# Layer-norm statistics of the first norm: arithmetic on one row instead of on columns

## What was changed

The columns are no longer computed first. The router matmuls run without anything between them; meanwhile the mean, the variance and 1/std are computed on the rows `srow`, `qrow` of 2048 elements on one partition, as the second layer norm already does. The finished bfloat16 rows are turned into columns by bfloat16 matmuls, and broadcast. The first block of `xn` is normalized ahead of copying out the logits. The 128x128 identity, its load, and the two DMAs that brought columns back into rows are gone.

```diff
-                w("tensor", "dv", t_stats_ev)
-                for tc in range(NT):
-                    mm(bank(4)[:, tc:tc + 1], srow[0:1, 128 * tc:128 * (tc + 1)],
-                       ones_c_f[0:1, 0:1], start=True, stop=True)
...
-                dve("tensor_scalar_mul", dsc[:], bank(4)[:, 0:NT], 1.0 / D, inc=False)
...
-                dve("reciprocal", r_c[:], v0c[:], inc=False)
-                dve("tensor_copy", rb_c[:], r_c[:], inc=False)
...
                 for h in range(HC):
-                    if h == 2:
...
-                        dma("d1", drow[0:1, :], bpool2[0:16, 0, 0:128])
-                        t_rows_dma = dma("d1", crow[0:1, :], bpool2[0:16, 0, 128:256])
-                    if h == 4:
...
                     for tb in range(TB):
...
                 t_rt_pe = c["pe"]
+                dve("tensor_scalar_mul", crow[:], srow[:], 1.0 / D, inc=False)
+                t_mu1 = dve("tensor_scalar_mul", drow[:], qrow[:], 1.0 / D)
+                w("scalar", "dv", t_mu1)
+                w("scalar", "gp", t_const_gp)
+                t_mu2 = act("activation", qrow[:], crow[:], AF.Square)
+                w("vector", "ac", t_mu2)
+                t_var = dve("tensor_tensor", srow[:], drow[:], qrow[:], ALU.subtract)
+                w("scalar", "dv", t_var)
+                t_sd = act("activation", qrow[:], srow[:], AF.Sqrt, bias=eps_sb[0:1, 0:1])
+                w("vector", "ac", t_sd)
+                dve("reciprocal", srow[:], qrow[:], inc=False)
+                t_r_bf = dve("tensor_copy", drow[:], srow[:])
+                w("tensor", "dv", t_r_bf)
+                for tc in range(NT):
+                    mm(bank(4)[:, tc:tc + 1], drow[0:1, 128 * tc:128 * (tc + 1)],
+                       ones_b[0:1, 0:1], start=True, stop=True)
+                for tc in range(NT):
+                    mm(bank(4)[:, NT + tc:NT + tc + 1], crow[0:1, 128 * tc:128 * (tc + 1)],
+                       ones_b[0:1, 0:1], start=True, stop=True, inc=(tc == NT - 1))
+                t_cols_pe = c["pe"]
+                dve("tensor_mul", qrow[:], crow[:], drow[:], inc=False)
+                w("vector", "pe", t_cols_pe)
+                t_rows = dve("tensor_scalar_mul", crow[:], qrow[:], -1.0)
+                dve("tensor_copy", r_c[:], bank(4)[:, 0:NT], inc=False)
+                t_cols_ev = dve("tensor_scalar", nmu_c[:], bank(4)[:, NT:2 * NT],
+                                -1.0, None, op0=ALU.mult)
+
+                t_reps_toks = []
+                for which, rowsrc in ((0, drow), (1, crow)):
+                    for tb in range(TB):
...
+                xn_tb(0)
                 w("vector", "pe", t_rt_pe)
                 for tb in range(TB):
                     dve("tensor_copy", lgt_f[:, 512 * tb:512 * (tb + 1)],
...
+                for tb in range(1, TB):
+                    xn_tb(tb)
```

More of the change, by code:

```diff
@@ L70, in build_nc @@
         ident_bf = sb("ident_bf", [8, 8], BF16)
-        ident_b128 = sb("ident_b128", [128, 128], BF16)
-        rb_c = sb("rb_c", [128, NT], BF16)
-        nmb_c = sb("nmb_c", [128, NT], BF16)
         ones_b = sb("ones_b", [128, 512], BF16)
@@ L214, in program @@
                 dma("d2", ltri_sb[:], ltri)
-                dma("d2", ident_b128[:], ident)
                 t_ltri = dma("d2", ident_bf[:], ident[0:8, 0:8])
@@ L278, in program @@
                              wr_hi[:].rearrange("p c e -> p (c e)"), ALU.subtract)
-                w("tensor", "dv", t_stats_ev)
-                for tc in range(NT):
-                    mm(bank(4)[:, tc:tc + 1], srow[0:1, 128 * tc:128 * (tc + 1)],
-                       ones_c_f[0:1, 0:1], start=True, stop=True)
-                for tc in range(NT):
-                    mm(bank(4)[:, NT + tc:NT + tc + 1], qrow[0:1, 128 * tc:128 * (tc + 1)],
-                       ones_c_f[0:1, 0:1], start=True, stop=True, inc=(tc == NT - 1))
@@ L286, in program @@
-                t_cols_pe = c["pe"]
-                w("vector", "pe", t_cols_pe)
-                dve("tensor_scalar_mul", dsc[:], bank(4)[:, 0:NT], 1.0 / D, inc=False)
[L290 to L295, removed]
@@ L296, in program @@
-                w("scalar", "dv", t_cvar)
-                t_csd = act("activation", v0c[:], w1c[:], AF.Sqrt, bias=eps_sb[:, 0:1])
-                w("vector", "ac", t_csd)
-                dve("reciprocal", r_c[:], v0c[:], inc=False)
-                dve("tensor_copy", rb_c[:], r_c[:], inc=False)
-                dve("tensor_scalar_mul", nmu_c[:], dsc[:], -1.0, inc=False)
-                dve("tensor_tensor", w1c[:], dsc[:], r_c[:], ALU.mult, inc=False)
-                t_colmath = dve("tensor_scalar_mul", nmb_c[:], w1c[:], -1.0)
@@ L305, in program @@
                 w("tensor", "dv", t_wrlo)
                 w("tensor", "d2", t_wrhi)
-                t_rows_dma = None
-                t_reps_toks = []
                 for h in range(HC):
-                    if h == 2:
[L311 to L321, removed]
-                        dma("d1", drow[0:1, :], bpool2[0:16, 0, 0:128])
-                        t_rows_dma = dma("d1", crow[0:1, :], bpool2[0:16, 0, 128:256])
-                    if h == 4:
[L325 to L338, removed]
@@ new lines, in program @@
+                t_cols_pe = c["pe"]
[8 more added lines that the diff above has]
+                    for tb in range(TB):
+                        if which == 1 and tb == 0:
+                            w("tensor", "dv", t_rows)
+                        if t_reps_toks:
+                            w("tensor", "dv", t_reps_toks[-1])
+                        mm(bank(7)[:, :], ones_b[0:1, 0:128],
+                           rowsrc[0:1, 512 * tb:512 * (tb + 1)], start=True, stop=True,
+                           inc=True)
+                        tk = c["pe"]
+                        w("vector", "pe", tk)
+                        t_reps_toks.append(dve("tensor_copy",
+                                               reps[:, which, 512 * tb:512 * (tb + 1)],
+                                               bank(7)[:, :]))
@@ L351, in program, with xn_tb @@
                 lgt_lo = bpool1[0:8, 1, :]
+                t_xn_tb = []
+                w("vector", "dv", t_reps)
+                def xn_tb(tb):
+                    sl = slice(512 * tb, 512 * (tb + 1))
+                    for h in range(HC):
+                        dve("tensor_tensor", tmpb[:, :], xhi[:, h, sl],
+                            reps[:, 0, sl], ALU.mult, inc=False)
+                        dve("tensor_tensor", xn[:, h, sl], tmpb[:, :],
+                            reps[:, 1, sl], ALU.add, inc=(h == HC - 1))
+                    t_xn_tb.append(c["dv"])
+                xn_tb(0)
                 w("vector", "pe", t_rt_pe)
@@ L375, in program @@
                 w("tensor", "d2", t_ltri)
-                w("tensor", "dv", t_colmath)
+                w("tensor", "dv", t_cols_ev)
                 for tc in range(NT):
@@ L421, in program @@
                 t_d = dve("tensor_tensor", dsc[:], v0c[:], nv1c[:], ALU.add)
-                w("gpsimd", "pe", t_cols_pe)
+                w("gpsimd", "dv", t_r_bf)
                 t_offz = gps("memset", offr[0:1, 0:E], 0.0)
```

## The computation

```python
def _layernorm(x, axis=-1, eps=1e-5):
    m = jnp.mean(x, axis=axis, keepdims=True)
    v = jnp.var(x, axis=axis, keepdims=True)
    return (x - m) / jnp.sqrt(v + eps)

xn = _layernorm(x, axis=-1)
x = x + attn(xn) + moe(xn)
# attn: qkv = xn @ w_qkv.T + b_qkv; 16 heads of 64; q = silu(q); k = softmax over tokens;
#       kv = k.T v per head; out = q kv; layernorm; * sigmoid gate; @ w_out.T + b_out
# moe:  logits = xn @ Wr.T (8 experts); top 2, softmax of the two, capacity 769 per expert;
#       sum over the two of weight * (xn @ We[expert])
```

## Baseline

| what | value |
|---|---|
| time of the kernel | 1119.88 us |
| the profiled execution: time / span of its slowest core | 1121.52 us / 1120.0 us |
| TensorE matmul (PE) busy | 894.1 us (80%) |
| VectorE (DVE) busy | 441.7 us (39%) |
| ScalarE (ACT) busy | 100.2 us (9%) |
| chain that ended last, by engine | PE 68%, DVE 16%, DMA 10%, issue 3% |
| mean granted TensorE clock of that core | 0.869 |

### Its profile

How to read it: one execution, slowest core, us unless ns; L and a number is a source line. 1 busy time by engine, 2 the same in 40 slices (tenths; PEclk the granted TensorE clock), 3 DMA queues, 4 the chain that set the end, 5 groups by cost and what they waited for, 6 DMA issues and landing times.

```text
span 1120.0 us, 11257 instructions; the slowest of 8 cores (1105.9 to 1120.0 us)
## 1 busy us (share of the span) xinstructions
PE 894.1 (80%) x3948; PEld 372.0 (33%) x3948; DVE 441.7 (39%) x700; ACT 100.2 (9%) x123; POOL 55.1 (5%) x51
## 2 busy tenths in 40 slices
PE   1547509999959996505549999999999999999992
PEld 0133203333354331100003344444444444444440
DVE  3532472023320017276763334444444444444441
ACT  1300003220002211512220000000000000000000
POOL 1100000000000000000000000000000000000344
PEclk9767759999958995855559999999999999999997
DMA  4681100031050022000000050404040504040376
GB/s 117 177 161 10 38 0 1 1 51 25 1 76 1 1 36 40 0 0 1 0 1 1 1 75 1 75 2 75 1 75 1 76 1 75 1 75 1 113 235 217
DMA packets 22359, 51.47 MB, mean 46 GB/s; under 512 B 4832, under 2 KB 4832, under 8 KB 21280
## 3 DMA queue, kind: packets, MB, share of 16 engines
q0 software_dynamic: 15152, 25.52, 15.3%
q1 hardware_dynamic: 4272, 12.63, 4.1%
q10 hardware_dynamic: 2880, 12.58, 3.0%
HBM read 67.86 MB, written 8.39 MB: 68 GB/s over the span
## 4 chain that ended last, share of the span: by engine, by line
PE 68%; DVE 16%; DMA 10%; issue 3%; ACT 1%; DVEq 1%; POOLq 0%; POOL 0%; ACTq 0%; SPq 0%
PE PS L170 68%; DVE ar L180 6%; DMA y<-fpool 6%; DVE scr_b L180 5%; DMA fpool<-x_fm 3%; DVE srow L180 2%; ACT bpool L187 1%; DVE reps L180 1%; DVE qrow L180 1%; DVEq L179 1%; DVE bpool L180 0%; ACT qrow L187 0%; DVE fpool L180 0%; DMA lraw<-wr_t 0%; DVE crow L180 0%
## 5 line engine op out<-in xcount | busy, mean ns | idle before, releaser
L170 PE MATMUL PS<-ar 128*128 128x512 bf16 (+1 forms) x3200 | 705.4, 378 | 21.7 <-DVE ar L180 8.8
L170 PEld LDWEIGHTS PS<-ar 128*128 128x128 bf16 x3200 | 304.0, 100 | 386.6 <-issue 56.4
L180 DVE SCALAR_TENSOR_TENSOR ar<-PS,lc,ar 128x512 bf16<-128x512 f32 x256 | 192.2, 751 | 251.0 <-PE PS L170 251.0
L180 DVE CAST ar<-PS 128x512 bf16<-128x512 f32 x96 | 66.4, 691 | 94.2 <-PE PS L170 90.3
L170 PE MATMUL PS<-ar,ones_c_b 128*1 128x512 bf16 x64 | 23.7, 511 | 49.7 <-ACT bpool L187 49.4
L187 ACT ACTIVATE ar<-PS 128x512 bf16<-128x512 f32 x64 | 38.2, 597 | 93.8 <-PE PS L170 93.7
L170 PE MATMUL PS<-bpool,wg_sb 64*128 64x512 bf16 x32 | 18.7, 584 | 28.6 <-DVE ar L180 28.6
L201 POOL DMA_DIRECT2D ar<-we x8 | 7.0, 874 | 673.0 <-PE PS L170 673.0
L194 POOL TENSOR_TENSOR fpool<-ar,fpool 128x1024 f32<-128x1024 bf16 x16 | 34.2, 2137 | 93.5 <-DVE ar L180 61.5
L170 PE MATMUL PS<-bias_b,ones_b 1*128 1x512 bf16 x96 | 37.3, 389 | 0.0
L187 ACT ACTIVATE bpool<-ar 128x2048 bf16<-128x2048 bf16 x16 | 30.6, 1910 | 71.1 <-DVE ar L180 68.4
(11 more groups left out here) (121 smaller groups left out, 317.4 us busy)
## 6 DMA issues: line engine op xcount, KB each, us to landing
ar<-we POOLq DMA_DIRECT2D x8, 2048.0 KB, 17.2
fpool<-x_tm SPq DMA_DIRECT2D x16, 512.0 KB, 4.2
y<-fpool ACTq DMA_DIRECT2D x16, 512.0 KB, 4.3
fpool<-x_fm SPq DMA_DIRECT2D x4, 1024.0 KB, 7.3
fpool<-x_fm ACTq DMA_DIRECT2D x4, 1024.0 KB, 6.3
ar<-wk_t POOLq DMA_DIRECT2D x1, 2048.0 KB, 18.9
ar<-wv_t POOLq DMA_DIRECT2D x1, 2048.0 KB, 16.3
ar<-wq_t POOLq DMA_DIRECT2D x1, 2048.0 KB, 17.4
```

What stands on the lines that cost most here:

```text
L170: i = eng.matmul(out, l, r, start=start, stop=stop)
L180: getattr(eng, name)(*a, **k).then_inc(S["dv"], 1)
```

## A guess before measuring

A VectorE and TensorE chain up to the K projection's start was the bound: row at 101, broadcasts to 117, normalization to 157.5 instead of 166.09. That is 8 to 9 us off 1119.9, giving 1111 us, range 1103 to 1119.

## On the chip

Change in run time: -0.83%.

| | before | after |
|---|---|---|
| time, median | 1122.13 us | 1111.79 us (11 runs, 1109.65 to 1114.37) |
| ratio of the runs, 95% interval | | 0.9917 (0.9904 to 0.9930) |
| profiled execution: time / span of its slowest core | 1121.52 / 1120.0 us | 1114.65 / 1113.0 us |
| TensorE matmul busy | 894.1 us (80%) | 877.8 us (79%) |
| VectorE busy | 441.7 us (39%) | 462.6 us (42%) |

The median before is of the 10 runs that were made beside those of the change; in three of these the chip was in a slower state, the ratio leaves them out, and without them the median is 1120.79 us. The ratio says 0.83% faster, about 9.3 us.

A forecast was written before the change was run, and what follows sets the result against it.

The forecast's parts named there:

- The step that said so: Ahead of the router matmuls: removing 32 float32 column transposes frees TensorE from 75.92 to 89.63, 13.7 us.
- The row arithmetic: On one partition, beside the router matmuls: 24.9 us as in the second layer norm, row ready at about 101.
- VectorE ends last: Before the broadcasts: row chain ready at about 101, router matmuls at about 100.7, almost balanced, row chain last.
- The two row operations and two small copies: Behind 1/std, ahead of the broadcasts: two VectorE row operations, 3.7 us by their shapes, and two tiny copies.
- The 32 bfloat16 transposes: On TensorE, turning rows into columns: estimated 2 us, hidden beside two VectorE row operations.
- The broadcasts: Eight broadcasts after the columns: 11.2 us as before, ending at about 117.
- The rest of the stretch: VectorE work after the broadcasts: same 40.7 us as before in a new order, ending at about 157.5.
- normalizing the first block ahead of the logits: In VectorE's order: gains nothing, since the copy of the transposed logits still stands behind the last block.
- the removed DMA round trip of the rows: Ahead of the broadcasts: its removal gains nothing, since router matmuls hid it.
- The rival: Router matmuls after idle TensorE: all 96 at doubled duration, 41 us instead of 24.6, kernel about 1127 us; held unlikely.

## Looking back

### Why the prediction was right

The forecast was 1111 us from 1119.9 us; the kernel took 1111.79 us, 0.9917 of the kernel before (0.9904 to 0.9930).

- **Main cause: 32 float32 transposes left the path.** They held TensorE for 13.7 us after the sums were copied out, and the router matmuls, the broadcasts and the normalization stood behind them in turn. With 32 float32 matmuls of that shape put back into the changed kernel, and nothing else, it took 1122.1 us, 1.0001 of the kernel before: the whole gain was gone. With nothing but these transposes (and the rows that they read) made bfloat16 in the kernel before, it took 1109.16 us, 0.9885: all of the gain was there. The step that said so was right.
- **The row arithmetic is cover, not gain.** The forecast had it ready 24.9 us after its start, as in the second layer norm, against 24.6 us of router matmuls beside it. Measured on the slowest core were 23.7 us (79.94 to 103.62) against 23.6 (80.09 to 103.72). The 1.2 us less is nearly the ScalarE table load that the second layer norm shows ahead of its square root (1.28 us) and that this place didn't need. With the two row operations behind it (mean times 1/std, 2.28 us, then its sign and rounding, 1.21 us) VectorE ends last, as forecast. It shows in the eight cores: the stretch from the first copy of the sums to the copy of the transposed logits varied from 96.5 to 98.6 us before, with TensorE in the chain, and is 87.7 us on every core with the change.
- **The terms.** The two row operations and two small copies behind 1/std were taken as about 4 us and took 4.4 (103.62 to 107.99). The 32 bfloat16 transposes, put at 2 us and hidden beside them, took 0.9 and were hidden. The broadcasts were taken as 11.2 us and took 11.8, 12.0 up to the next step: on the slowest core before, the first four ran at a granted clock of 1.00, in steps of 1.38 us, and the last at 0.50, in steps of 1.59; with the change all seven behind the first, which came after a 3.89 us wait of TensorE, ran at 0.50. The rest of the stretch was taken as 40.7 us and took 41.1. Together the terms gave 8 to 9 us; the stretch became shorter by 8.8 us on the slowest core and by 9.8 us on the mean of the eight.
- **Order and DMA round trip.** The forecast gave nothing for normalizing the first block ahead of the logits. With that block put back behind them the stretch was 87.8 us on every core, against 87.7. It also held the removed DMA round trip of the rows to be hidden; the kernel before with only its transposes changed still had it, and was as fast (1109.16 us).
- **The clock.** The rival was that the router matmuls would all run at the lower of TensorE's two levels (1.2 GHz instead of 2.4) after an idle TensorE, for 1127 us. They did start there: on the slowest core the timeline shows steps of 0.43 us for one matmul from 80.09 to about 85.6, at a granted clock of 0.50, and of 0.22 us after that, at 1.00. But the kernel before paid this too. There the transposes kept TensorE busy right up to the router matmuls, at a granted clock of 0.50 all the while, and the router matmuls began at the lower level as well. Counted up to the first step of 0.22 us, they stayed there for 3.3 to 5.9 us before (mean of the cores 4.5) and for 2.9 to 5.5 us with the change (mean 4.4). With the change it cost nothing: the stretch is 87.7 us on the core with 2.9 us as on those with 5.5. Even on the slowest of these the router matmuls ended (103.72) within 0.1 us of the row of 1/std (103.62), and VectorE could use the columns, done at 104.7, only at 106.0. Before, the stretch was 96.5 us on the three cores with 3.3 to 3.4 us and 98.6 us on the one with 5.9.
- **What the forecast did not see.** It took everything outside of the stretch as unchanged. In the two profiles the sums were copied out 3.5 us later with the change on the mean of the cores (69.4 against 65.9 us), and what follows the stretch was 2.8 us shorter (1106.9 - 69.4 - 87.7 = 949.8 us against 1116.0 - 65.9 - 97.5 = 952.6 us). The two nearly cancel, and so the time came out near the sum for the stretch alone: that part is luck. Of the 2.8 us, 1.7 lie between the copy of the transposed logits and the issue of the last expert's weights, 822.1 us on the mean of the cores before and 820.4 with the change; it was 822.1 too in the kernel before with bfloat16 transposes, and no run isolated it. The later start may come from the dropped load of the identity, behind which the K weights had been queued: with that load put back the kernel took 1108.45 us and the sums came 2.0 us earlier, but the ratio, 0.9887 (0.9854 to 0.9920), overlaps that of the change. Over all six profiles the three kernels with the load have the sums earlier (65.9 to 67.4 us) than the three without (68.3 to 69.4). This is a hint, and the cause stays open.

On the price of the row arithmetic the Trainium skill, "VectorE: DVE Perf Modes", "The perf-mode tier table (the rule you actually need)", gives 2293 ns for a float32 `tensor_tensor` of 2048 elements. The trace agrees, for operations that mix float32 and bfloat16 operands: 2.28 us for 1x2048, and 2.29 us for the 128x2048 subtraction ahead of it:

```profile
67.45 2.29 DVE L177 TENSOR_TENSOR ar<-fpool,ar 128x2048 bf16<-128x2048 f32 x1
...
103.72 2.28 DVE L177 TENSOR_TENSOR qrow<-crow,drow 1x2048 f32<-1x2048 bf16 x1
```

In these rows one partition costs as much as 128.

### What to carry to other kernels

A float32 matmul that only moves a row into columns can cost far more than its one element per partition suggests: 32 of them took 13.7 us here, and 0.9 us in bfloat16. Where the rounding can be borne, look for a type of two bytes before moving the arithmetic elsewhere. Arithmetic on one long row is slow (23.7 us for 2048 tokens), and free only while something as long runs beside it on another engine. Here the two were equal to 0.1 us, so a faster router would gain nothing more. The old column arithmetic with bfloat16 transposes left 2.9 us less on the path, on the mean of the cores, though the ratios of the two kernels, 0.9885 (0.9861 to 0.9910) and 0.9917 (0.9904 to 0.9930), just overlap. When one part of a change looks like the cause, put that part back alone and do it alone; here the two agreed (1.0001 and 0.9885 of the kernel before).

### What the runs showed of the hardware that was not expected

**The float32 transposes cost fifteen times the bfloat16 ones, at the same clock.** A transpose loads 128 elements of the row as weights and multiplies them by one element. The kernel before, TensorE instructions that write or read the float32 ones column, those of the first row, 70 to 95 us (engine, instruction, count: shortest/median/longest ns, first and last start, forms):

```profile
L170 PEld LDWEIGHTS PS<-ones_c_f,srow x32: 282/328/328, 75.9 to 82.5; 1*128 1x128 f32 x32
L170 PE MATMUL PS<-ones_c_f,srow x32: 338/347/347, 75.9 to 82.5; 1*128 1x1 f32 x32
```

The kernel before with its transposes in bfloat16, the same view, 77 to 79 us:

```profile
L170 PEld LDWEIGHTS PS<-ones_c_b,crow x16: 97/99/100, 77.5 to 77.9; 1*128 1x128 bf16 x16
L170 PE MATMUL PS<-ones_c_b,crow x16: 158/160/160, 77.6 to 78.0; 1*128 1x1 bf16 x16
```

The granted clock was 0.50 in both. Each float32 transpose is two pairs of a weight load (328 ns) and a matmul (347 ns), and the 32 come 13.7 / 32 = 0.43 us apart. A bfloat16 one is one pair (99 and 160 ns), and they come 0.91 / 32 = 0.03 us apart. The changed kernel's bfloat16 transposes took the same 0.9 us at a granted clock of 1.00. Which of the two instructions sets the step is not shown: both are longer in float32. The Trainium skill, "TensorE: Matmul & The Clock Gate", "Weight-path perf modes — Fast Weight Load (FWL) and DoubleRow", says that fast weight load is on when the number of weights is 128 and the type is not float32. Both loads here have 128 columns, and the trace agrees in direction, 99 against 328 ns; no run separates fast weight load from what else differs between the two types.

**A busy TensorE stayed at the lower clock.** On every core the transposes of the kernel before filled TensorE without a gap for 13.7 us, and the granted clock was 0.50 from their first to their last. It rose to 1.00 only 3.3 to 5.9 us into the router matmuls behind them. The slowest core, in windows (us: length, busy time and instructions of PE, PEld, DVE, ACT and POOL, granted clock, DMA share, GB/s):

```profile
75.92:89.63 13.71, 13.71 (x64) 13.70 (x64) 0.18 (x1) 0.00 (x0) 1.43 (x2) 0.50 0.72 111
89.63:92.97 3.34, 3.34 (x9) 1.01 (x9) 1.35 (x8) 0.52 (x2) 0.00 (x0) 0.50 0.32 39
92.97:96.21 3.24, 3.24 (x16) 1.31 (x15) 0.13 (x1) 0.00 (x0) 0.00 (x0) 1.00 0.00 0
```

The changed kernel, slowest core, the router matmuls behind an idle TensorE, in the same columns:

```profile
80.09:85.59 5.50, 5.50 (x13) 1.62 (x14) 3.11 (x3) 1.91 (x1) 0.84 (x1) 0.50 0.65 122
85.85:103.34 17.49, 17.49 (x83) 7.05 (x81) 15.07 (x3) 2.00 (x1) 0.56 (x1) 1.00 0.17 15
```

On the mean of the eight cores the router matmuls stayed at the lower level for 4.5 us behind the busy stretch and for 4.4 us behind the idle one.
